# Last stage row by row, its row 0 started inside causal attention, with ScalarE rounding row 0's products

### What does this kernel compute?

```python
def bit_linear(x, w, b):
    gamma_x = jnp.clip(jnp.max(jnp.abs(x), axis=-1, keepdims=True), 1e-05, None)
    scale_x = 127.0 / gamma_x
    x_dq = jnp.clip(jnp.round(x * scale_x), -128.0, 127.0) / scale_x
    ...
    return jnp.einsum('bsd,hd->bsh', x_ste, w_ste) + b
# x = x + gate * causal_attention(layernorm(x))
# n = layernorm(x)
# h = silu(bit_linear(n, gate_w, gate_b)) * bit_linear(n, val_w, val_b)   # 1024 wide
# x = x + gate * bit_linear(h, out_w, out_b)
```

### What does the change do?

The last stage becomes a class, `Bit`, built inside causal attention on that stage's eight PSUM banks, and each engine goes from the one into the other in one block. Row 0's variance is taken in step 7 of attention's loop, its centring and peak ahead of row 1's weighting, its rounding ahead of row 1's residual add. The root (`rstd`) enters as a factor of the rounding in place of a normalised copy. The inverse scale is split by GpSimd per row, its rows are copied by ScalarE, and GpSimd's product of bias and gate moves ahead. Dummy matmuls go from 8 + 38 pairs between the stages to 5 behind row 0's transposes, and from 10 to 4 pairs ahead of the last transposes. ScalarE rounds row 0's products, VectorE row 1's. The products lie in memory that an earlier stage left (`swi_raw`). Empty lines and plain renamings are cut.

```diff
@@ Norm @@
+    def sums(self, nc, dve, tiles):
+        for r in tiles:
             nc.vector.bn_aggr(self.mean_var[:, r], self.stats[:, r]).then_inc(self.moments, 1)
...
         some = slice(tiles[0], tiles[-1] + 1)
         nc.vector.tensor_scalar(self.var[:, some], self.mean_var[:, some, 1], self.eps, self.scale, ALU.add,
                                 ALU.mult).then_inc(self.var_ready, len(tiles))
+    def rooted(self, dve, r):
+        dve.wait_ge(self.rstd_ready, self.base + r + 1)
+    def on_vector(self, nc, dve, tiles=None, beside=()):
+        self.sums(nc, dve, range(self.n) if tiles is None else tiles)
         for work in beside:
             work()
         dve.wait_ge(self.rstd_ready, self.summed)
...
@@ -1945,6 +1951,9 @@
     ps_x = [bank[:, 0:C] for bank in banks_f]
     ps_q = banks_f[1][:].rearrange("p (h t) -> p h t", h=CH)
     free = banks_f[0][:, 0:P]
+    bit = Bit(nc, Phase(nc, ctx, g.stretch, "bit"), g,
+              [bank[:].rearrange("p g t -> p (g t)") for bank in ps_s + ps_p]
+              + [bank[:].rearrange("p h b q -> p (h b q)") for bank in ps_o] + [bank[:] for bank in banks_f])
     tri_ready = ph.sem("tri_ready")
     q_ready = ph.sem("q_ready")
     qt_made = ph.sem("qt_made")
...
@@ -1985,6 +1994,11 @@
         pool.wait_ge(qt_ready, 1)
         for n in range(1, NGC):
             block_queries(nc.gpsimd, n, qbd_ready)
+        bit.gpsimd(pool)
+    @block.sync
+    def _(sp):
+        bit.sync(sp)
     @block.vector
     def _(dve):
@@ -2039,9 +2053,14 @@
                 weighed(0)
             if n == HALF + 3:
                 added(0)
+                dve.wait_ge(stats_done, 1)
+                bit.norm.sums(nc, dve, [0])
+        bit.centred(dve, 0)
         weighed(1)
+        bit.rounded_input(dve, 0)
         added(1)
         dve.wait_ge(stats_done, NT)
+        bit.vector(dve)
     @block.scalar
     def _(act):
@@ -2071,6 +2090,7 @@
             if n == HALF + 1:
                 factors_taken(0)
         factors_taken(1)
+        bit.scalar(act)
     @block.tensor
     def _(pe):
@@ causal attention, end of TensorE's part @@
         result(NT - 1)
-        keep_busy(nc, g, ps_s[0][:, 0], 8)
+        bit.tensor(pe)
@@ the last stage: VectorE @@
-        def inputs():
...
-        def inverse_parts():
...
+    def centred(self, dve, r):
+        nc, step = self.nc, self.step
+        step(nc.vector.tensor_scalar(self.cen[:, r], self.g.x[:, r], self.norm.mean(r), None, ALU.subtract))
+        step.on(nc.vector.tensor_reduce(self.peak[:, r:r + 1], self.cen[:, r], AX.X, ALU.max, apply_absolute_value=True))
+    def rounded_input(self, dve, r):
+        nc, step, norm = self.nc, self.step, self.norm
+        top, per, factor, rstd = (t[:, r:r + 1] for t in (self.top, self.per, self.factor, norm.rstd))
+        norm.rooted(dve, r)
+        dve.wait_ge(self.steps, step.n)
+        step(nc.vector.tensor_scalar(top, self.peak[:, r:r + 1], rstd, 1e-5, ALU.mult, ALU.max))
+        nc.vector.reciprocal(per, top).then_inc(self.per_ready, 1)
+        dve.wait_ge(self.per_ready, r + 1)
+        step(nc.vector.scalar_tensor_tensor(factor, per, 127.0, rstd, ALU.mult, ALU.mult))
+        nc.vector.tensor_scalar(self.rnd[:, r], self.cen[:, r], factor, MAGIC_ROUND, ALU.mult,
+                                ALU.add).then_inc(self.q_ready, 1)
+    def scales(self, dve, r):
+        nc, g, step = self.nc, self.g, self.step
+        nc.vector.tensor_scalar(self.scale[:, r], g.gw[:, 0:2], self.top[:, r:r + 1], 1.0 / 127.0, ALU.mult,
+                                ALU.mult).then_inc(self.scale_ready, 1)
+        step.on(nc.vector.tensor_scalar(self.least[:, r:r + 1], self.per[:, r:r + 1], g.gw_inv[:, 1:2], 1e-5, ALU.mult,
+                                        ALU.mult))
+        dve.wait_ge(self.scale_ready, r + 1)
+        step.on(nc.vector.tensor_scalar(self.out_scale[:, r:r + 1], self.scale[:, r, 1:2], g.gw[:, 2:3], g.gates[:, 7:8],
+                                        ALU.mult, ALU.mult))
...
         def inverse(r):
-            step.on(nc.vector.reciprocal(inv_h[:, r:r + 1], size_h[:, r:r + 1]))
+            nc.vector.reciprocal(inv_h[:, r:r + 1], size_h[:, r:r + 1]).then_inc(self.inv_h_ready, 1)
         def rounded(r):
+            dve.wait_ge(self.inv_h_ready, r + 1)
             for i in range(2):
                 nc.vector.tensor_scalar(hid[:, r, half(i)], hid[:, r, half(i)], inv_h[:, r:r + 1], MAGIC_ROUND,
-                                        ALU.mult, ALU.add).then_inc(h_ready, 1)
-            step.on(nc.vector.tensor_tensor(scale_h[:, r:r + 1], size_h[:, r:r + 1], out_scale[:, r:r + 1], ALU.mult))
+                                        ALU.mult, ALU.add).then_inc(self.h_ready[r], 1)
+        def out_scaled(r):
+            step.on(nc.vector.tensor_tensor(self.scale_h[:, r:r + 1], size_h[:, r:r + 1], self.out_scale[:, r:r + 1],
+                                            ALU.mult))
...
-        norm.on_vector(nc, dve)
-        inputs()
-        inverse_parts()
+        self.norm.sums(nc, dve, [1])
+        self.scales(dve, 0)
+        self.centred(dve, 1)
+        self.rounded_input(dve, 1)
+        self.scales(dve, 1)
         product(0, 0)
         half_peak(0, 0)
         product(0, 1)
...
         product(1, 0)
         after(sized)
         inverse(0)
-        after(step.n)
-        rounded(0)
+        out_scaled(0)
         half_peak(1, 0)
         product(1, 1)
         after(step.n)
@@ -2335,108 +2358,155 @@
         step_size(1)
         after(step.n)
         inverse(1)
+        rounded(1)
+        out_scaled(1)
         after(step.n)
-        rounded(1)
-        after(step.n)
         for r in range(NT):
             output(r)
@@ the last stage: ScalarE, GpSimd @@
-    @block.scalar
-    def _(act):
+    def scalar(self, act):
+        nc, g = self.nc, self.g
+        def queries(r):
+            act.wait_ge(self.qt_made, r + 1)
+            nc.scalar.activation(self.qxt[:, r], self.ps_q[r], ACT.Identity, bias=g.minus_magic[:]).then_inc(
+                self.qt_ready, 1)
+        def inverses(r):
+            act.wait_ge(self.parts_made, r + 1)
+            nc.scalar.copy(self.inv_rows[:, r], self.ps_i[:, r]).then_inc(self.inv_rows_ready, 1)
+        def silu(r, i):
+            act.wait_ge(self.scale_ready, r + 1)
+            act.wait_ge(self.gate_made, 2 * r + i + 1)
+            nc.scalar.activation(self.act_g[:, r, self.half(i)], self.ps_g[i], ACT.Silu,
+                                 scale=self.scale[:, r, 0:1]).then_inc(self.silu_ready, 1)
         nc.scalar.preload_act_table_set("silu_and_others")
...
+        queries(0)
+        inverses(0)
+        silu(0, 0)
+        queries(1)
+        silu(0, 1)
+        inverses(1)
+        silu(1, 0)
+        silu(1, 1)
+        act.wait_ge(self.magic_ready, 1)
+        act.wait_ge(self.inv_h_ready, 1)
+        for i in range(2):
+            nc.scalar.activation(self.hid[:, 0, self.half(i)], self.hid[:, 0, self.half(i)], ACT.Identity,
+                                 bias=self.magic[:], scale=self.inv_h[:, 0:1]).then_inc(self.h_ready[0], 1)
         for r in range(NT):
             for i in range(2):
-                act.wait_ge(gate_made, 2 * r + i + 1)
-                nc.scalar.activation(act_g[:, r, half(i)], ps_g[i][:], ACT.Silu, scale=scale[:, r, 0:1]).then_inc(
-                    silu_ready, 1)
-        for r in range(NT):
-            for i in range(2):
-                act.wait_ge(ht_made, 2 * r + i + 1)
-                nc.scalar.activation(qht[:, r, blocks(i)], ps_t[i][:], ACT.Identity, bias=g.minus_magic[:]).then_inc(
-                    ht_ready, 1)
-    @block.gpsimd
-    def _(pool):
-        norm.on_gpsimd(nc, pool, g)
+                act.wait_ge(self.ht_made, 2 * r + i + 1)
+                nc.scalar.activation(self.qht[:, r, self.blocks(i)], self.ps_t[i], ACT.Identity,
+                                     bias=g.minus_magic[:]).then_inc(self.ht_ready, 1)
+    def gpsimd(self, pool):
+        nc, g, split = self.nc, self.g, self.split
+        def with_bias(r):
+            nc.gpsimd.tensor_tensor(self.base[:, r], g.x[:, r], self.gated_bias[:], ALU.add).then_inc(self.base_ready, 1)
+        def inverse_parts(r):
+            inv, rest, parts = self.inv[:, r:r + 1], self.inv_rest[:, r:r + 1], self.inv_parts[:, r]
+            pool.wait_ge(self.per_ready, r + 1)
+            split(nc.gpsimd.tensor_scalar(inv, self.per[:, r:r + 1], 127.0, None, ALU.mult))
+            split(nc.gpsimd.tensor_copy(parts[:, 0], inv.to_broadcast([P, PARTS])))
+            split(nc.gpsimd.tensor_tensor(rest, inv, parts[:, 0, 0:1], ALU.subtract))
+            split(nc.gpsimd.tensor_copy(parts[:, 1], rest.to_broadcast([P, PARTS])))
+            split(nc.gpsimd.tensor_tensor(rest, rest, parts[:, 1, 0:1], ALU.subtract))
+            nc.gpsimd.tensor_copy(parts[:, 2], rest.to_broadcast([P, PARTS])).then_inc(self.parts_ready, 1)
```

(160 more changed lines are left out.)

81 lines of the change are left out of this document (22 added, 59 removed).

### What did one profiled run look like?

The page is one execution under the profiler, slowest core; times in us unless marked ns, Lnnn a source line. Parts: engine busy times, 40 slices in busy tenths (PEclk is TensorE's granted clock), DMA queues, the critical chain, the costliest instruction groups (busy, mean ns, idle before and its releaser), DMA issues.

```text
span 241.1 us, 6221 instructions; the slowest of 8 cores (238.6 to 241.1 us)
## 1 busy us (share of the span) xinstructions
PE 214.3 (89%) x2503; PEld 183.7 (76%) x2503; DVE 165.2 (68%) x396; ACT 131.2 (54%) x272; POOL 102.5 (43%) x113
## 2 busy tenths in 40 slices
PE   0086898999999999999999999999999979999893
PEld 0082488987979999999998876765898968889251
DVE  0789999565736687455565989988466655676791
ACT  2198750445428566456548257876777147770432
POOL 1278301497720099888831029960100189001300
PEclk9999999999999999999999999999999999999999
DMA  5999999999530016551000960001100000000001
GB/s 84 281 378 314 337 320 323 356 327 307 199 136 0 0 42 220 156 194 46 3 0 3 262 204 1 3 0 6 6 0 0 3 0 3 5 3 3 0 3 44
DMA packets 11740, 27.55 MB, mean 114 GB/s; under 512 B 4094, under 2 KB 5246, under 8 KB 10688
## 3 DMA queue, kind: packets, MB, share of 16 engines
q1 hardware_dynamic: 11472, 26.33, 34.6%
q0 software_dynamic: 240, 0.83, 1.1%
HBM read 26.86 MB, written 0.26 MB: 112 GB/s over the span
## 4 chain that ended last, share of the span: by engine, by line
PE 63%; DVE 17%; POOL 5%; DMA 4%; issue 4%; ACT 4%; SPq 1%; DVEq 0%; POOLq 0%; ACTq 0%
PE moe_ps_g L1425 8%; PE moe_ps_u L1425 7%; PE moe_ps_y L1448 6%; DMA wkv_xs<-in_x_all 4%; PE ca_ps_s L1814 3%; PE ca_ps_o L1826 2%; PE ca_ps_m L1793 2%; ACT causal_prob L2067 2%; PE swi_ps_g L1425 2%; PE ret_ps_bank L189 2%; POOL experts_low L886 2%; PE ca_ps_q L1840 2%; PE causal_ps_s L2096 2%; PE swi_ps_u L1425 2%; POOL experts_low L1297 2%
## 5 line engine op out<-in xcount | busy, mean ns | idle before, releaser
L1297 POOL TENSOR_TENSOR experts_low<-ahead_moe_raw,experts_high 128x768 fp32r<-128x768 f32 x18 | 35.1, 1969 | 19.7 <-ACT experts_high L1244 19.7
L189 PE MATMUL wkv_ps_free<-all_ones_bf 128*128 128x128 bf16 x280 | 19.1, 235 | 13.1 <-POOL wkv_shift L472 13.1
L189 PEld LDWEIGHTS wkv_ps_free<-all_ones_bf 128*128 128x128 bf16 x280 | 18.3, 106 | 13.6 <-issue 13.5
L1668 DVE TENSOR_REDUCE ca_neg_max<-ca_ps_m 128x2 fp32r<-128x512 f32 x32 | 20.5, 685 | 2.5 <-PE ca_ps_m L1793 2.4
L1745 ACT ACTIVATE ca_prob<-ca_ps_s 128x512 f32<-128x512 f32 x32 | 16.9, 601 | 7.3 <-PE ca_ps_s L1814 6.9
L1342 DVE TENSOR_TENSOR moe_hid_l<-moe_hid,moe_hid_h 128x512 fp32r<-128x512 f32 x12 | 14.2, 1194 | 7.5 <-ACT moe_hid_h L1278 7.4
L886 POOL TENSOR_TENSOR experts_low<-ahead_moe_raw,experts_high 128x768 fp32r<-128x768 f32 x8 | 16.3, 2058 | 1.2 <-DVE ret_yn L846 1.0
L1244 ACT CAST experts_high<-ahead_moe_raw 128x768 fp32r<-128x768 f32 x18 | 15.0, 834 | 1.9 <-PE moe_ps_y L1448 1.9
L1306 DVE TENSOR_TENSOR moe_silu<-moe_silu,moe_ps_u 128x512 f32<-128x512 f32 x12 | 8.2, 687 | 10.7 <-ACT moe_silu L1250 10.7
L1448 PE MATMUL moe_ps_y<-experts_high,moe_hid_h 128*128 128x256 f32 x52 | 14.8, 285 | 0.4 <-DVE moe_hid_l L1386 0.4
L2067 ACT ACTIVATE causal_prob<-causal_ps_s,causal_neg 128x128 f32<-128x128 f32 x32 | 11.4, 371 | 6.4 <-DVE causal_neg L2000 6.4
(11 more groups left out here) (395 smaller groups left out, 649.2 us busy)
## 6 DMA issues: line engine op xcount, KB each, us to landing
ahead_moe_raw<-in_moe_w SPq DMA_DIRECT2D x13, 768.0 KB, 6.6
swi_w_swi_raw<-in_swi_w SPq DMA_DIRECT2D x1, 2304.0 KB, 10.7
wkv_xs<-in_x_all SPq DMA_DIRECT2D x4, 512.0 KB, 9.1
all_v<-in_ctx SPq DMA_DIRECT2D x2, 1024.0 KB, 14.1
all_vt<-in_ctx_t SPq DMA_DIRECT2D x1, 2048.0 KB, 24.4
all_bit_wq<-in_ca_k SPq DMA_DIRECT2D x1, 1024.0 KB, 19.5
ahead_ret_pack<-in_ret_pack SPq DMA_DIRECT2D x1, 1024.0 KB, 21.4
all_bit_raw<-in_bit_gate_w SPq DMA_DIRECT2D x1, 1024.0 KB, 22.3
```

The costliest lines, as they stand in the source:

```text
L189: nc.tensor.matmul(bank[:, 0:P], g.ones_bf[:], g.ones_bf[:], start=True, stop=True)
L1297: nc.gpsimd.tensor_tensor(g.low[:, t % ring], g.moe_raw[:, t % RAW], g.high[:, t % ring], ALU.subtract).then_inc(low_ready, 1)
L1668: nc.vector.tensor_reduce(neg_max[:, u % 2, :, m, MAXROW:MAXROW + 1], ps_m[(NBLK * u + m) % 3][:], AX.X, ALU.max, negate=True).then_inc(ma ...
```

### How fast was the old version?

| | |
|---|---|
| time, median of 2 | 243.23 us (243.11 to 243.36) |
| profiled execution: its time | 243.06 us |
| its span, slowest core (all: 238.6 to 241.1) | 241.1 us |
| granted TensorE clock of that core, share of 2.4 GHz | 0.999 |
| 216 to 219 us: PE, DVE, ACT, POOL busy | 3.00, 1.54, 1.52, 0.00 us |
| 219 to 224 us: PE, DVE, ACT, POOL busy | 4.72, 3.66, 0.46, 1.33 us |
| 224 to 228 us | 3.63, 2.60, 1.65, 1.71 us |
| 228 to 232 us | 4.00, 3.90, 1.38, 0.00 us |
| 232 to 236 us | 3.55, 3.59, 1.77, 0.00 us |
| 236 to 241.1 us | 1.19, 0.48, 0.77, 0.00 us |

### What happened to the run time?

The kernel now needs 1.0% less time.

| | before | after |
|---|---|---|
| time, median | 242.74 us (16 executions) | 240.00 us (17 executions) |
| ratio, 95% interval | | 0.9896 (0.9867 to 0.9926) |
| profiled execution: its time, its span | 243.06, 241.1 us | 238.43, 236.5 us |
| median core of the profiled execution | 240.0 us | 235.8 us |

What follows compares the result with a forecast made beforehand. VectorE was taken to bound the last stage, before and after. Gains of 3.9 us before the first product and 0.4 behind it, less 0.2 for thinner dummy work, gave 243.2 - 4.1 = 239.1 us, range 238.0 to 240.7.

Steps and rivals of the forecast that it cites:

- The first product starts 3.9 us earlier: Last stage: row 0's first gated product starts near 223.4 us instead of 227.34, with row 0's early work in VectorE's waits.
- VectorE's chain behind row 1's add: Before the first product: statistics and sums 1.0 us, row 0's scales 0.6, row 1's centring 0.75, rounding 0.9, scales 0.6, collisions 0.5.
- collisions with GpSimd: Allowance of 0.5 us on VectorE between row 1's residual add and the first gated product.
- The delay of row 1's add: Row 0's sums, centring, peak and rounding, taken ahead of row 1's residual add, delay it by 0.3 to 0.4 us.
- From there only 0.4 us goes, by the rounding that leaves VectorE: First product to row 1's transposes: of 7.5 us about 0.4 goes, as ScalarE takes row 0's rounding, 0.88 us on VectorE.
- VectorE's order as unchanged: From the first gated product on, the order of the products stays the same as before the change.
- ScalarE's rounding: Row 0's products: ScalarE rounds them in two operations, about 1.27 us, ahead of its two evictions.
- The tail from row 1's transposes to the end stays 6.3 us: Kernel's end: from row 1's transposes on, with evictions of 1.27 us among it, the time stays 6.3 us.
- 0.2 us for the thinner dummy work: Last stage: 0.2 us of the 4.3 us gain is deducted for fewer dummy matmuls.
- the way to a slower kernel at 244.5 us: Last stage: cut dummies drop TensorE to 1.2 GHz, real matmuls double, 244.5 us; slower by over 2% given 0.03.

### Why the prediction held its range, and where its sum went wrong

The prediction was 239.1 us in a range of 238.0 to 240.7, 4.1 us faster; measured were 240.0 us, and by ratio 2.5 us. That the time fell into the range was in part luck: the kernel before, 243.2 us when the prediction was made, measured 242.7 over 16 executions, which hides about 0.5 us of what the gain fell short. Times here are device times; the path is the time from row 1's residual add to the transposes of row 1's products, after which 6.2 to 6.3 us follow in both kernels. The main cause of the gain is row 0's early entry: its sums, centring, peak and rounding run in VectorE's waits during attention's second half, and its products run beside row 1's input. With the change whole the path is 12.18 us, before it 16.62. With row 0's work put back behind row 1's add, and the clock kept up by dummy matmuls, it is 15.56 us, and the kernel then took 242.81 us against 242.78 before the change; with the same dummies in TensorE's waits and row 0 early, 12.29 us and 238.59. The main cause of what is missing is TensorE's clock, which fell from 2.4 to 1.2 GHz in this stage on some cores: with those dummies (7 pairs around row 1's input and 4 before each row's output), the path hardly changed, core runs with a mean clock below 0.985 went from 34 of 144 to 2 of 32, and the ratio to the kernel before fell from 0.9896 to 0.9818 (0.9792 to 0.9843, three executions), 4.4 us instead of 2.5.

- *"The first product starts 3.9 us earlier."* Right mechanism, too small: counted from row 1's add, row 0's first gated product starts after 3.97 us in place of 9.16, 5.2 us earlier. VectorE's chain behind row 1's add was put at 4.35 us and took 3.49 (218.57 to 222.06). The 0.5 us in it for collisions with GpSimd were not needed: a bound (`bit_least`) that took 0.77 us on 128x2 beside GpSimd's additions took 0.21 on 128x1. The delay of row 1's add was put at 0.3 to 0.4 us and was 0.07 (5.10 us from row 0's add to row 1's, 5.03 before).
- *"From there only 0.4 us goes, by the rounding that leaves VectorE."* Wrong in sign: the stretch from the first product to row 1's transposes grew from 7.46 to 8.21 us. The step that failed was to take VectorE's order as unchanged and to let ScalarE's rounding cost only half of what VectorE saved. The 0.88 us that left VectorE were nearly used up by waits on VectorE itself: ScalarE took row 1's input (0.48 us) ahead of row 0's second SiLU, so that the second product came 1.83 us behind the first in place of 1.33, and the fourth waited 0.27 us for TensorE. VectorE began row 1's rounding 6.88 us after the first product, 6.92 before the change. Behind that, row 1's transposes came 1.33 us after the rounding's start in place of 0.54, because TensorE was still at row 0's output: ScalarE began to round only at 226.82, behind its last SiLU, 0.64 us after VectorE had the inverse, took 1.51 us in place of VectorE's 0.88 (the prediction had 1.27), and had its evictions to do behind that. With the whole change but VectorE rounding row 0's products as before, the transposes came 0.23 us sooner and the time was the same within its interval (240.56 us, ratio 0.9909, 0.9862 to 0.9956).
- *"The tail from row 1's transposes to the end stays 6.3 us."* It took 6.2.
- *"0.2 us for the thinner dummy work."* The worst-sized term: about 1.9 us, the distance between the ratios with and without dummies in the waits. The prediction named the fall to 1.2 GHz as the way to a slower kernel at 244.5 us, as if it came whole or not at all. A mean clock below 0.985, which no core run of the kernel before had, came on 34 of 144 core runs, and since the slowest of eight cores makes the time, on that core in 15 of 18 executions. That the mechanism is strong enough to make the kernel slower is shown twice: the kernel before with its dummies cut took 247.14 us against 242.54, and the changed kernel with row 0 late and no more dummies 248.24.

Two errors of opposite sign, 1.3 us too little gain forecast ahead of the product and 1.1 too much behind it, left the path's gain right at 4.4 against 4.3 us; that agreement is luck. The clock then took what the sum had not held back. The page "TensorE: Matmul & The Clock Gate" of the Trainium skill, section "A second HAM failure mode: psum-queue depth-cycling", tells of a kernel, one that cycles through PSUM banks, in which TensorE idles briefly between groups of matmuls so often that its clock goes back and forth between the two levels. The traces agree in part: TensorE's waits in this stage of the changed kernel are 0.6 us and less, but in the trace that caught the fall, that with VectorE rounding row 0's products, each of the two cores fell once in the stage and came back once. Its section "What's actually happening" says that the hardware's watch on TensorE's activity runs free and does not start anew with the kernel. Two cores of one execution with the same instructions and busy times, one falling to 0.50 and one staying at 1.00, agree with that; that this is the reason for the difference no run here shows.

Not settled is why the clock stays low on one core and returns on another once it has fallen. The timed executions carry no trace, so that their lost clock lay in this stage rests on the two cores caught there and on the dummies that removed most of it. What of the 2.5 us other chips would keep is open too: the ratios come from more than one chip, each with its own runs of the kernel before. In one of the four executions with dummies in the waits two cores still lost clock, and it took 245.83 us.

### What carries over to other kernels?

When a stage's order is tightened, dummy matmuls that seemed to fill idle time can be what held TensorE's clock. Give the new order its own, in the waits the new trace shows and only there, and read the granted clock of all cores over many executions, since one profiled execution missed here what 16 of 18 showed. Starting the next stage's first tile in the waits of the last paid 3.3 us of path, while moving an operation to an engine that is busy at that moment and slower at it paid nothing: before moving work, read what the receiver has queued at the instant the input is ready.

### What did the runs show of the hardware that was not expected?

- The clock fell after much less than a standstill: in a stretch with 1.56 us of TensorE's time busy in 2, and no idle time of its matmuls over 0.35 us, on two of eight cores and not on the six others with the same work. After a standstill of 3.3 to 4.3 us it fell on every core of the two profiled executions that had one, and on three of eight cores of the kernel with cut dummies it stayed at 1.2 GHz for about 16 us of real products, though PE's busy time read 2.00 of 2.00 us in most of it. On the five others it was back after 3 to 4 us of the same work: PE's busy share did not tell them apart.
- Seven pairs of dummies, 1.1 us of TensorE time in waits, and four before each output were worth 1.9 us of kernel time by ratio. Nine more pairs, seven of them beside row 0's products, lengthened the path by 0.65 us (12.94 against 12.29).
- Two roundings of 128x512 f32 within SBUF took ScalarE 1.51 us and VectorE 0.88. The page "SBUF — State Buffer" of the Trainium skill, section "Who interferes with whom", says that VectorE's two-port operations and GpSimd lock each other out for a whole instruction. The 0.77 us of `bit_least` on 128x2 beside GpSimd's addition before the change agree. VectorE's centring of 128x256 does not, if it is such an operation, which no run shows: row 1's began at 219.80 inside GpSimd's root of 0.66 us, row 0's at 215.51 inside GpSimd's addition of 0.73 us, and each took 0.34 us, where two normalisations of 128x256 with GpSimd idle took 0.73 us in the kernel before.
